# The mask of four of sixteen heads added by VectorE in PSUM instead of by a matmul

## What was changed

For the second bank of the second half (heads 12 to 15) of each batch the mask matmul in S is left out, and the first head's matmul starts the bank. VectorE instead adds a mask tile to the bank, in PSUM, ahead of its maximum. GpSimd builds the mask tile of a batch, two batches ahead, from the causal rows and the batch's padding row, which one more DMA spreads over 100 partitions. The scores in ST keep their mask matmuls.

```diff
-                def masked(out, lhs, rhs, heads, left, right):
-
-                    nc.tensor.matmul(out[0:T, 0:4 * T], lhs, rhs[:, :, :].rearrange("p a n -> p (a n)"),
-                                     start=True, stop=False, skip_group_check=True)
+                def masked(out, lhs, rhs, heads, left, right, here=True):
+
+                    if here:
+                        nc.tensor.matmul(out[0:T, 0:4 * T], lhs, rhs[:, :, :].rearrange("p a n -> p (a n)"),
+                                         start=True, stop=False, skip_group_check=True)
                     for j in range(4):
                         last = nc.tensor.matmul(out[0:T, j * T:(j + 1) * T], left(heads + j), right(heads + j),
-                                                start=False, stop=True, skip_group_check=True)
+                                                start=not here, stop=True, skip_group_check=True)
...
                     for a in range(2):
                         last = masked(SC[:, a, :], keep["ones_ident"][:, :], pad_rhs[t % SLOTS], HALF * h + 4 * a,
-                                      lambda head: qs[u][0:STACK, head, cols], lambda head: ks[u][0:STACK, head, cols])
+                                      lambda head: qs[u][0:STACK, head, cols], lambda head: ks[u][0:STACK, head, cols],
+                                      here=(h, a) != (1, 1))
...
                     n = 2 * t + h
                     dve.wait_ge(s_mm, n + 1)
                     wait_from_one(dve, minus_ready, n)
+                    if h == 1:
+                        dve.wait_ge(mask_built, t + 1)
+                        groups = SC[:, 1, 0:4 * T].rearrange("p (j n) -> p j n", n=T)
+                        dve.tensor_tensor(groups, groups, mask[t % SLOTS][:, :].rearrange("p (a n) -> p a n", a=1)
+                                          .to_broadcast([T, 4, T]), ALU.add).then_inc(mask_added, 1)
+                        dve.wait_ge(mask_added, t + 1)
                     dve.tensor_reduce(top.rearrange("p (a j) -> p a j", a=2),
...
+                    sp.dma_start(pad_rows[u][:, :], dram["mask_row"][t:t + 1, :].to_broadcast([T, T])).then_inc(pad_loaded[u], 16)
...
+                def build_mask(t):
+                    pool.wait_ge(pad_loaded[t % SLOTS], 3 * 16 * (t // SLOTS + 1))
+                    wait_from_one(pool, mask_added, t - SLOTS + 1)
+                    pool.tensor_tensor(mask[t % SLOTS][:, :], pad_rows[t % SLOTS][:, :], keep["causal_rows"][:, :], ALU.add)\
+                        .then_inc(mask_built, 1)
...
+                build_mask(0)
+                build_mask(1)
                 for t in range(B + 2):
+                    if t + 2 < B:
+                        build_mask(t + 2)
```

More of the change, by code:

```diff
@@ L264, in stage_attn0 @@
         xb = x1 = ring("xb", SLOTS, [T, D])
+        pad_rows, mask = ring("pad_rows", SLOTS, [T, T], BF16), ring("mask", SLOTS, [T, T], BF16)
         pad_lhs, pad_rhs = ring("pad_lhs", SLOTS, [T + 1, T], BF16), ring("pad_rhs", SLOTS, [T + 1, 4, T], BF16)
@@ L292, in stage_attn0 @@
              "rstd", "xn", "xnT_mm", "xnT", "absmax")]
-        blank = sem("blank")
+        blank, mask_built, mask_added = sem("blank"), sem("mask_built"), sem("mask_added")
         mask_eq, mask_neg, mask_stored = sem("mask_eq"), sem("mask_neg"), sem("mask_stored")
@@ L550, in scores @@
                     if h == 0:
-                        pe.wait_ge(pad_loaded[t % SLOTS], 2 * 16 * (t // SLOTS + 1))
+                        pe.wait_ge(pad_loaded[t % SLOTS], 3 * 16 * (t // SLOTS + 1))
                     wait_from_one(pe, top_ready, 2 * t + h)
```

## The computation

```python
# B, T, D, H, DK = 32, 100, 256, 16, 16; q from layernorm(x), k and v from ctx_1024
logits = jnp.einsum('bhqd,bhkd->bhqk', qh, kh) / jnp.sqrt(jnp.float32(DK))
logits = jnp.where(causal_mask[None, None, :, :], logits, neg_inf)
logits = jnp.where(mask[:, None, None, :] != 0, logits, neg_inf)
alphas = jax.nn.softmax(logits, axis=-1)
context = jnp.einsum('bhqk,bhkd->bhqd', alphas, vh)
```

## Baseline

| | whole span | 200 to 240 us |
|---|---|---|
| length | 732.5 us | 40 us |
| TensorE (PE) busy | 503.6 us (69%) | 37.47 us |
| VectorE (DVE) busy | 484.2 us (66%) | 32.98 us |
| ScalarE (ACT) busy | 434.4 us (59%) | 32.47 us |
| GpSimd (POOL) busy | 233.0 us (32%) | 26.42 us |
| granted TensorE clock | 0.838 | 1.00 |

### Its profile

The page is one execution under the profiler, slowest core; times in us unless marked ns, Lnnn a source line. Parts: engine busy times, 40 slices in busy tenths (PEclk is TensorE's granted clock), DMA queues, the critical chain, the costliest instruction groups (busy, mean ns, idle before and its releaser), DMA issues. The chain is left out here.

```text
span 732.5 us, 13472 instructions; the slowest of 8 cores (722.9 to 732.5 us)
## 1 busy us (share of the span) xinstructions
PE 503.6 (69%) x4830; PEld 433.2 (59%) x4830; DVE 484.2 (66%) x1084; ACT 434.4 (59%) x751; POOL 233.0 (32%) x257
## 2 busy tenths in 40 slices
PE   0473699898999999889619988887100038439884
PEld 0462688787888887667409987876100037127662
DVE  0543578888897876666425753999988935536872
ACT  0732588787887788756315544886946723336551
POOL 0330355656667564131200003534007802400000
PEclk9965789999999999999859999988655566555997
DMA  5368846766666566333240000000000056896100
GB/s 127 92 158 165 245 115 154 158 145 146 143 157 153 124 149 154 59 85 107 76 157 1 1 0 1 0 1 0 0 0 0 0 129 141 140 177 129 43 7 11
DMA packets 61429, 66.88 MB, mean 91 GB/s; under 512 B 28832, under 2 KB 58677, under 8 KB 59445
## 3 DMA queue, kind: packets, MB, share of 16 engines
q1 hardware_dynamic: 57789, 62.32, 37.8%
q10 hardware_dynamic: 3576, 3.71, 2.1%
HBM read 48.06 MB, written 17.96 MB: 90 GB/s over the span
## 5 line engine op out<-in xcount | busy, mean ns | idle before, releaser
L876 DVE TENSOR_REDUCE b_S<-b_S 100x8 f32<-100x800 f32 x64 | 63.6, 994 | 31.2 <-PE b_S L538 31.2
L714 ACT CAST b_qs<-b_ST 16x400 bf16<-16x400 f32 x128 | 56.0, 483 | 42.3 <-PE b_ST L563 41.4
L723 ACT ACTIVATE b_p<-b_ST 100x400 f32<-100x400 f32 x128 | 57.4, 500 | 8.7 <-PE b_ST L538 7.8
L72 PE MATMUL h_ST<-w_gate_high,h_oq_high 128*100 128x256 f32 x24 | 8.6, 359 | 77.8 <-DVE h_oq_low L1669 77.7
L997 POOL TENSOR_TENSOR b_rstd<-b_ve,neg_half 100x1 f32<-100x1 f32 x32 | 17.8, 557 | 120.2 <-DVE b_ve L907 120.2
L72 PEld LDWEIGHTS h_ST<-w_gate_high,h_oq_high 128*100 128x100 f32 x24 | 5.3, 220 | 78.4 <-DVE h_oq_low L1669 78.4
L535 PE MATMUL b_S<-b_pad_rhs,ones_ident 101*100 101x400 bf16 x128 | 44.5, 348 | 9.1 <-issue 9.1
L72 PE MATMUL c_P<-c_xhigh,c_w_up_high 128*128 128x400 f32 x96 | 36.8, 383 | 17.4 <-ACT up L1128 10.0
L538 PEld LDWEIGHTS b_S<-b_ks,b_qs 96*100 96x100 bf16 x512 | 44.0, 131 | 6.5
L538 PE MATMUL b_S<-b_ks,b_qs 96*100 96x100 bf16 x512 | 46.1, 214 | 0.0
L538 PEld LDWEIGHTS b_ST<-b_qs,b_ks 112*100 112x100 bf16 x512 | 42.5, 127 | 6.1
(11 more groups left out here) (334 smaller groups left out, 1780.1 us busy)
## 6 DMA issues: line engine op xcount, KB each, us to landing
b_qs<-scratch_q SPq DMA_DIRECT2D x16, 400.0 KB, 7.4
scratch_k<-b_kp SPq DMA_DIRECT2D x8, 600.0 KB, 5.2
b_ks<-scratch_k SPq DMA_DIRECT2D x8, 600.0 KB, 6.8
scratch_q<-b_qp SPq DMA_DIRECT2D x8, 600.0 KB, 3.8
b_ks<-scratch_k SPq DMA_DIRECT2D x8, 400.0 KB, 8.2
b_qs<-scratch_q SPq DMA_DIRECT2D x16, 200.0 KB, 4.9
scratch_xn1T<-xnT SPq DMA_DIRECT2D x28, 100.0 KB
up<-scratch_xn1T SPq DMA_DIRECT2D x7, 400.0 KB, 8.0
```

The costliest lines, as they stand in the source:

```text
L72: last = nc.tensor.matmul(out, left[a](c), right[b](c), start=(n == 0), stop=(n == len(terms) - 1))
L714: nc.scalar.copy(qs[t // G % 2][STACK:ROWS, HALF * h + 4 * b:HALF * h + 4 * b + 4, t % G * T:(t % G + 1) * T], ST[(4 * t + 2 * h) % len(ST ...
L723: nc.scalar.activation(p[r][:, :, :].rearrange("p j n -> p (j n)"), ST[n % len(ST)][0:T, 0:4 * T], ACT.Exp).then_inc(p_ready, 1)
L876: dve.tensor_reduce(top.rearrange("p (a j) -> p a j", a=2), SC[:, :, 0:4 * T].rearrange("p a (j n) -> p a j n", n=T), AX_X, ALU.max)\
```

## Timing with the edit

The kernel now needs 0.61% more time.

| | before | after |
|---|---|---|
| time, median | 738.81 us (733.92 to 742.15, 22 runs) | 743.75 us (736.94 to 761.46, 22 runs) |
| ratio | 1 | 1.0061, 95% interval 1.0042 to 1.0081 |
| first to last reciprocal, median of the cores | 269.9 us | 273.8 us |

The kernel became 0.61% slower, 4.5 us (0.0061 x 738.8). Two of the runs after (749.03 and 761.46 us) fell in a slower state, in which some cores are granted a lower clock, and the ratio leaves such runs out. The two profiled executions took 734.33 and 742.82 us.

The account below looks back on a forecast made before the run. In the first attention TensorE and VectorE were both taken as nearly full. Per batch, 0.35 us delay less 0.18 us gained leaves 0.17 us, or 5.5 us in 32 batches on 738.1 us: 743 us, range 734 to 753 us.

Parts of the forecast that it names:

- both large terms: First attention, per batch: 0.18 us gained by TensorE from the matmul left out, and 0.35 us average delay from VectorE's addition.
- What comes off the engine is 0.18 us per batch: TensorE, first attention: one mask matmul less per batch frees 0.18 us, 5.8 us over 32 batches if all counted.
- The addition delays TensorE in 12 of 21 batches by its whole length: First attention: VectorE is behind at the reciprocal in about 12 of 21 batches; its 0.62 us addition then delays TensorE, averaging 0.35 us.
- The path through the normalised heads: First attention: TensorE mainly waits for normalised heads "on"; VectorE, late at the reciprocal, passes on 0.35 us per batch on average.
- GpSimd's small additions and the extra row loads lie beside the path: Side work of the change, building mask tiles and loading rows: claimed to lie beside the path, with no time counted.
- The way to the other side, 732 us,: First attention: VectorE's idle 7 us in 40 absorb the addition, TensorE alone limits, time falls 5.8 us to 732 us.

## Review

### Why the prediction was right, and where it was off

The forecast was 743 us, with 734 to 753 us as its range and within 1% as its likeliest outcome; measured were 743.75 us, 0.61% over before. Direction and net size were right. That the net came out so close is in part luck: in the pipeline's steady part both large terms under it were too big, their errors cancelled in part, and one of the paths was missing. The ruler for this is the loop, the 31 batches from VectorE's first reciprocal to its last in the first attention, as the median of the eight cores in one profiled execution: 269.9 us before and 273.8 us after.

**The main cause.** The addition on VectorE (573 ns per batch, 18.3 us in all) costs more than the matmul gives back. With the mask matmul merely left out the loop takes 267.2 us, 2.7 us less than before; with the addition in its place it takes 273.8 us, 6.65 us more than that. The difference is the measured 3.95 us. The addition put in with the matmul kept costs 4.9 us over the same kernel without it.

**A part of it is TensorE's clock.** The forecast did not reckon with it. With the change the granted clock fell from 1.00 to 0.50 for about 3.4 us in the middle of the loop on five of eight cores, before on none. On one core TensorE had been busy for only 0.60 of the 2 us ahead of it. On the three cores without a fall the loop takes 272.2 us, so the change costs 2.3 us there and 1.6 us go with the falls. Falls came only in kernels with added VectorE work; no run took them apart from that work.

**What the 6.65 us are made of.** VectorE work of about the same length (557 ns per batch) put behind the negative maxima costs 3.5 us, and behind the normalised heads 3.75 us; without the falls of the clock it is 2.6 and 2.9 us. That is the price of a busier VectorE. The mask tiles, the row loads and the wait for them cost 0.5 us in the loop, less than the cores differ. The remaining 2.65 us (2.0 without the falls) come only with the addition ahead of the maximum. There the negative maxima are late, and TensorE waits for them in order to transpose them: 6.1 us of waits on its weight loads with the change, 0 us before, with the matmul merely left out and with the equal work behind the maxima. That the 2.65 us are this wait is an inference from the two going together; the stand-in work was a maximum in SBUF, not an addition in PSUM, and the shares are taken as if they simply added up.

**"What comes off the engine is 0.18 us per batch", taken in full in the net: too large in the loop.** 0.18 us is what the matmul occupies, but leaving it out alone returned 2.7 us of 5.8 us there, 0.09 us per batch. TensorE then waited longer elsewhere, on one core 3.3 instead of 1.7 us for the low part of the heads and 5.2 instead of 2.1 us for the normalised rows of an earlier batch. Beside the addition it was worth 1.45 us by the medians, and 2.9 us on the cores whose clock did not fall. The whole time fell by 4.5 us (2.3 to 6.7) with the matmul left out, which is too coarse to tell 2.7 from 5.8 us.

**The addition delays TensorE in 12 of 21 batches by its whole length, 0.35 us on average or 11.3 us: too large in the loop.** It cost 6.65 us, 0.21 us per batch. The length was nearly right (0.62 us taken from the nearest row, 0.573 us measured). The Trainium skill, page "VectorE: DVE Perf Modes", section on the TRN2 errata, states that an fp32 tensor_tensor add takes (N + 151)/0.96 ns. By that rule 400 columns would take 574 ns, an estimate; the trace agrees with its 573 ns, here with one operand in PSUM. What failed was the share. The forecast counted only whether VectorE was waiting at the reciprocal. It did not count the idle time that came earlier in the same batch: VectorE's wait for the scores shrank from 12.9 to 2.6 us between 120 and 300 us, and took up most of the 12.6 us (22 batches of 573 ns) that the addition brought there. In whole times the change took 1.22% or 9.0 us more than the kernel with the matmul merely left out (1.0061 less 0.9939); this holds the start as well, and its uncertainty of some 3 us does not exclude 11.3 us.

**The path through the normalised heads: right, but only a part.** TensorE's wait for them grew from 17.6 to 20.3 us. The forecast had no term for the chain from the maximum over its negative to its transposition. Before the change TensorE's weight loads never waited there, but the slack was short: in one batch 0.87 us between the end of VectorE's work on the negative maxima and their transposition, and 0.07 us in the same place with the change, which puts 0.6 us ahead of it.

**"GpSimd's small additions and the extra row loads lie beside the path": right in the loop, not at the start.** In the loop they cost 0.5 us at most. But the first scores start at 66.1 to 66.7 us (medians of the cores) in the kernels that have them and at 63.6 to 64.5 us in those that don't; three more DMA issues ahead of the first store of keys make 1.16 us of that on one core. How the rest arises was not tried. The kernel with this side work alone took 738.14 us, a ratio of 1.0020 (0.9997 to 1.0043), so it is small in the whole time. The loop and the start together would give more than the 4.5 us measured; where some of it is taken up in the later stages stays open.

**The way to the other side, 732 us,** with the addition absorbed by VectorE's idle time and TensorE the only limit, did not come about. Most of the addition was absorbed, but TensorE was not the only limit: even without any addition the loop returned less than half of the matmul.

### What to carry to other kernels

When two engines are each more than four fifths busy and tied by short chains, neither's work need be worth its full length: here, in the loop, a matmul was worth 47% of its time (2.7 of 5.8 us) and VectorE work 20 to 36% of it (3.5 to 6.65 us for about 18 us). To move work between them, compare the two discounted prices, and look for the idle time that precedes the work in the same period, not only at the next meeting point. Look also for a chain that the main engine takes up within the next microsecond: here about half a microsecond of VectorE work per batch cost 3.5 us behind the maxima and 6.15 us ahead of them (6.65 less 0.5 us of side work). And look at the clock of every core before comparing stretches: on the cores without a fall the change cost 2.3 us, by the median of all 3.95 us.

### What the runs showed of the hardware

An addition on VectorE with both operands in SBUF, 500 columns, took 0.67 us when GpSimd was idle beside it. On core 3 it started ten times while GpSimd was 0.2 to 0.7 us into a product of two tiles (0.83 us). Five times it ended 0.53 or 0.54 us after that product. The other five a GpSimd subtraction of two tiles (1.70 us) followed at once, and the addition ended 0.54 or 0.55 us after that one: at its longest it took 2.83 us, up to 123.60 us, where the subtraction ended at 123.06 us. The GpSimd subtraction kept its usual 1.70 us. The mean over 32 was 1.01 us. A GpSimd instruction with one input tile that was already running (1.50 us) did not lengthen it: 0.67 us.

The Trainium skill, page "GPSIMD Engine Reference", section "Specifications", states that GpSimd's SBUF interfaces are shared with VectorE and contend with instructions that have two SBUF inputs. The trace agrees with that: the addition of the change, with one input in PSUM, stayed between 569 and 583 ns, also where it overlapped a GpSimd instruction on two tiles of 0.83 or 1.02 us, and a maximum over 400 columns of one SBUF tile between 557 and 564 ns, also beside those of 0.83 and 1.70 us.
